# Spline and attention passes of a graph network: VectorE's waits on its own steps move to a second semaphore that is cleared per block

## The chip, the cores and the metric

One core of a Trainium2 chip runs the whole program in one launch. The metric is the device time in microseconds; of before there are three runs and one profiled execution.

## The reference

Four graph layers, each followed by a layer norm, on 6250 nodes of 64 channels and 200000 edges sorted by destination. The change lies in the first two layers:

```python
def _spline_conv(x, src, dst, u, w, root, bias, n_nodes):   # layer 0, twice
    h0 = x @ w[0]
    h1 = x @ w[1]
    uc = u[:, None]
    msg = (1.0 - uc) * h0[src] + uc * h1[src]
    agg = jax.ops.segment_sum(msg, dst, num_segments=n_nodes)
...
    ef = edge_label @ trans_weight                          # layer 1
    node_feat = x[row] * x[col]
    att = jax.nn.sigmoid(_leaky_relu(node_feat @ attention_weight) + _leaky_relu(ef @ edge_attention_weight))
    wef = ef * att
    wnf = x[col] * att
    wsf = x[row] * att
```

Layer 1 sums and maximises these over `row` and over `col`. Layers 2 (graph convolution) and 3 (graph attention) are not touched.

## The kernel before

Each of the 128 partitions holds 1568 consecutive edges (T = 1568 columns), worked through in 98 blocks of B = 16 columns: a loop of IT = 49 turns with two halves, h = 0 and h = 1, each with its own buffers.

`spline_pass` runs twice. In a block GpSimd (POOL) issues 16 indirect DMAs (L520) that gather `rows` from `spline_table`; VectorE (DVE) waits for the 16 landings on `gathered`, makes the messages with two whole-block operations (L675, L677), runs a segmented sum through 16 small dependent steps (L683), builds one-hot tables of the next block for TensorE (L646 and L647 in the first pass only; L649, L650 in both), and reads the rank that TensorE counted (L695, L697). ScalarE copies the next block's indices (`stage_index`) once the second of these steps is done, so POOL is allowed to gather one block ahead of VectorE. SP stores `run` when the last step is done.

`attention_pass` runs once. Per block POOL issues 16 gathers (L1095) and 16 scatters (L1103), in the order gather of the next block, scatter of this one. VectorE makes `pen` (L1181) and 16 dependent `xdst` steps (L1187) ahead of the landing, then, when `rows` has landed, the score (L1191 to L1200), waits for ScalarE's sigmoid (L1134), writes the message (L1205 to L1210) and runs 32 steps (L1218, L1222), each waiting for the one two before it. The first turn is written out ahead of the loop (`both_halves(0, True)`): there `i` is a Python number, so the waits of its two blocks are constants already.

In both passes one semaphore, `stepped`, counts every VectorE step over the whole pass. `after()` waits on it for VectorE's own step, and ScalarE, TensorE, POOL and SP wait on it for a block's stages. Inside the loop the awaited value depends on `i`: VectorE's sequencer works it out into a register with an instruction of its own ahead of the waiting one (L670 in the spline passes, L1178 in the attention pass). An instruction that has to wait for two semaphores gets a small separate instruction in front that takes the wait written last.

## Time and profile before

| | us |
|---|---|
| median of 3 runs (15460.98 to 15468.31) | 15466.0 |
| the profiled execution | 15468.05 |
| its span, first to last instruction | 15466.3 |
| POOL busy | 10827.4 (70%) |
| DVE busy | 9124.3 (59%) |
| PE busy | 8038.9 (52%) |
| ACT busy | 2678.6 (17%) |

The two spline passes lie between 75 and 4420 us of the span, the attention pass between 4579 and 8650 us. A line of the profile names engine, source line and operation; the source line is that of the kernel before. An engine's idle time is put down to what ended it. POOL's instruction is busy while the descriptors of an indirect DMA are made, not while its data move.

### The profile page before, as it was taken

To read this page: it belongs to the slowest core of one execution; us is meant where nothing else is said; L and a number is where in the kernel's file an instruction comes from. 1 tells how busy PE (TensorE), PEld (TensorE's weight loads), DVE (VectorE), ACT (ScalarE), POOL (GpSimd) and SP (SyncE) were. 2 spreads that over 40 slices of the span, in tenths; PEclk is the share of its full clock that TensorE was granted. 3 is DMA by queue.
4 is the path that set the end of the run, shared out by engine and by line. 5 is a ranking of instruction groups with operands and counts; after the bars stand their busy time and mean duration, and the time that the engine had idled before them with its cause. 6 is when DMAs were issued, how large, how long until landed. Compare 5 with 4: busy or idle time off the path is not lost. (4 is left out here: it accounts for less than half of the span.)

```text
span 15466.3 us, 188390 instructions
## 1 busy us (share of the span) xinstructions
PE 8038.9 (52%) x54366; PEld 5769.7 (37%) x54366; DVE 9124.3 (59%) x20892; ACT 2678.6 (17%) x6925; POOL 10827.4 (70%) x10524
## 2 busy tenths in 40 slices
PE   4444455544431001000100355787787999699997
PEld 4444444444420000000000113786786555444443
DVE  5555554444444444444444696665665777587776
ACT  2222222222210000000000232111111111122222
POOL 6777777777767777777777401677777777588886
PEclk9996555555555555555555565899998999699998
DMA  2222223333323333333333574121121222122222
GB/s 81 71 72 71 72 62 95 102 102 100 103 76 99 94 93 99 94 93 99 94 93 97 196 272 157 38 44 38 42 44 35 48 50 49 27 72 70 73 72 60
DMA packets 631954, 1295.15 MB, mean 84 GB/s; under 512 B 219506, under 2 KB 366135, under 8 KB 606403
## 3 DMA queue, kind: packets, MB, share of 16 engines
q1 hardware_dynamic: 279776, 776.44, 14.5%
q0 software_dynamic: 337792, 456.35, 13.7%
q10 hardware_dynamic: 14337, 61.82, 1.1%
q8 instruction: 17, 0.28, 0.0%
q14 instruction: 32, 0.25, 0.0%
HBM read 623.75 MB, written 671.67 MB: 84 GB/s over the span
## 5 line engine op out<-in xcount | busy, mean ns | idle before, releaser
L520 POOL DMA_INDIRECT rows<-spline_table,index x3136 | 3204.0, 1022 | 1097.0 <-issue 1001.8
L867 POOL DMA_INDIRECT rows<-gcn_table,index x2548 | 2511.8, 986 | 1009.4 <-issue 716.4
L907 PE MATMUL p_slots<-part,one_lo 128*128 128x208 bf16 (+1 forms) x25872 | 2972.5, 278 | 447.0 <-DVE one_lo L925 446.8
L907 PEld LDWEIGHTS p_slots<-part,one_lo 128*128 128x128 bf16 x25872 | 2372.0, 98 | 1046.9 <-DVE one_lo L925 490.1
L1103 POOL DMA_INDIRECT sent<-a_msg,a_place x1568 | 1628.4, 1039 | 478.1 <-issue 477.8
L1157 PE MATMUL a_p_score<-tw_att,a_label 128*128 128x16 f32 x196 | 59.0, 381 | 3633.2 <-DMA a_label_row<-in_label_rows 3633.2
L1095 POOL DMA_INDIRECT a_rows<-att_table,a_index x1568 | 1486.2, 948 | 484.7 <-issue 477.3
L1471 POOL DMA_INDIRECT e_rows<-soft_table,e_index x1176 | 1469.8, 1250 | 375.3 <-issue 328.8
L1513 PE MATMUL e_p_slots<-soft_part,e_one_lo 128*128 128x455 bf16 x8232 | 1652.7, 363 | 0.0
L1157 PEld LDWEIGHTS a_p_score<-tw_att,a_label 128*128 128x128 f32 x196 | 49.2, 311 | 3779.7 <-issue 3779.1
L675 DVE TENSOR_TENSOR msg<-rows,weight 128x1024 f32<-128x1024 f32 x196 | 241.5, 1232 | 1879.9 <-DMA rows<-spline_table,index 1879.9
L1191 DVE TENSOR_TENSOR a_product<-a_rows,a_xdst 128x1024 f32<-128x1024 f32 x98 | 120.1, 1226 | 2070.4 <-DMA a_rows<-att_table,a_index 2070.4
L595 PE MATMUL p_turn<-ident_b,one_lo 128*128 128x128 bf16 x1568 | 242.8, 310 | 1688.8 <-DVE rank L697 1681.6
L1513 PEld LDWEIGHTS e_p_slots<-soft_part,e_one_lo 128*128 128x128 bf16 x8232 | 816.4, 99 | 803.9 <-issue 59.1
L625 PE MATMUL p_look<-seen,lo_tf 128*128 128x49 f32 x3136 | 903.2, 422 | 213.6 <-ACT earlier L546 213.6
L683 DVE SCALAR_TENSOR_TENSOR run<-run,keep,msg 128x65 f32<-128x65 f32 (+1 forms) x3136 | 896.7, 286 | 111.9
L625 PEld LDWEIGHTS p_look<-seen,lo_tf 128*128 128x128 f32 x3136 | 799.1, 319 | 266.4 <-ACT earlier L546 266.4
L954 DVE TENSOR_TENSOR picked<-p_slots,one_hi 128x832 f32<-128x832 f32 (+1 forms) x588 | 685.0, 1165 | 308.4 <-PE p_slots L907 302.1
L595 PEld LDWEIGHTS p_turn<-ident_b,one_lo 128*128 128x128 bf16 x1568 | 159.7, 141 | 1714.3 <-issue 1706.9
L957 DVE TENSOR_REDUCE rows<-picked 128x64 f32<-128x832 f32 (+1 forms) x588 | 681.7, 1159 | 10.2
L546 ACT ACTIVATE earlier<-p_same 128x1280 bf16<-128x1280 f32 x392 | 484.9, 1237 | 930.5 <-PE p_same L608 930.5
L607 PE MATMUL p_same<-lo_t 128*128 128x128 bf16 x1568 | 479.1, 306 | 235.3 <-ACT lo_tf L556 235.3
(425 smaller groups left out, 16034.8 us busy)
## 6 DMA issues: line engine op xcount, KB each, us to landing
running_dst<-a_run SPq DMA_DIRECT2D x98, 1600.0 KB
running_src<-s_run SPq DMA_DIRECT2D x98, 1600.0 KB
running<-e_run_rows SPq DMA_DIRECT2D x98, 656.0 KB
s_rows<-sent ACTq DMA_DIRECT2D x98, 584.0 KB, 6.9
keys<-key_rows SPq DMA_DIRECT2D x200, 256.0 KB, 3.3
running<-run SPq DMA_DIRECT2D x98, 520.0 KB
rows<-spline_table,index POOLq DMA_INDIRECT x3136
running<-run SPq DMA_DIRECT2D x98, 512.0 KB
```

Of the source, the lines that this page charges most:

```text
L520: pool.indirect_dma_start(out=rows[h][:, k, :], out_offset=None, in_=table, in_offset=offsets(index[h][:, k:k + 1])).then_inc(gathered[h], 16)
L546: nc.scalar.activation(flat(earlier[q % 2][:]), flat(p_same[:, 0:PAIRS, :]), ACT.Relu).then_inc(same_sb, 1)
L625: nc.tensor.matmul(p_look[:, kk, 0:J], lo_tf[q % 2][:, k, :], seen[q % 2][:], start=True, stop=False)
L683: step(nc.vector.scalar_tensor_tensor(run[h][:, k, :], before, keep[h][:, k:k + 1], msg[h][:, k, :], ALU.mult, ALU.add))
L867: pool.indirect_dma_start(out=rows[h][:, K + k, :], out_offset=None, in_=table, in_offset=offsets(index[h][:, k:k + 1])).then_inc(gathered ...
L907: ins = nc.tensor.matmul(to, one_lo[h][:, q, e:e + P], flat(part[:, q, :, :]), start=q == 0 and part_no == 0, stop=q == CLASSES - 1 and pa ...
L954: step(nc.vector.tensor_tensor(picked[g][:], slots(g), mask, ALU.mult))
L957: step(nc.vector.tensor_reduce(rows[h][:, GROUPS[g], :], picked[g][:], AX.X, ALU.add))
L1095: pool.indirect_dma_start(out=rows[h][:, k, :], out_offset=None, in_=table, in_offset=offsets(index[h][:, k:k + 1])).then_inc(gathered[h], 16)
L1103: pool.indirect_dma_start(out=sent, out_offset=offsets(place[h][:, k:k + 1]), in_=msg[h][:, k, 0:SENT], in_offset=None).then_inc(scattered ...
L1471: pool.indirect_dma_start(out=rows[h][:, K + k, :], out_offset=None, in_=table, in_offset=offsets(index[h][:, k:k + 1])).then_inc(gathered ...
L1513: ins = nc.tensor.matmul(p_slots[g][:, k, 0:Z * WIDE_CLASS], one_lo[h][:, q, e:e + P], flat(part[:, q, :, :]), start=q == 0 and part_no == ...
```

## The change

`stepped` keeps only the steps that another engine waits for: in a spline block the second message step (USED) and the last step, so 2 counts a block; in an attention block the score (SCORED), the places (PLACED) and the last step, so 3. All other VectorE steps count on a new semaphore, `linked`, which VectorE clears at the end of each block; `after()` waits on it for a plain constant. Each block begins with a wait on `stepped` for the end of the block before, which takes a register. The diff, cut to its core:

```diff
-    per = 2 + B + 2 * count + 4 * rank
+    USED, per, INIT = 1, 2, 8
+    LINKS = B + 1 + 2 * count + 3 * rank
...
-        stepped = sem("stepped")
+        stepped, linked = sem("stepped"), sem("linked")
...
-                    act.wait_ge(stepped, INIT + per * n - (per - 2))
+                    act.wait_ge(stepped, INIT + per * (n - 1) + USED)
...
-                    n = [0]
-
-                    def step(ins):
-                        ins.then_inc(stepped, 1)
-                        n[0] += 1
+                    n, links = 2 * i + h, [0]
+
+                    def link(ins):
+                        ins.then_inc(linked, 1)
+                        links[0] += 1
 
                     def after():
 
-                        dve.wait_ge(stepped, INIT + per * (2 * i + h) + n[0])
+                        dve.wait_ge(linked, links[0])
 
                     dve.wait_ge(staged[h], i + 1)
 
                     dve.wait_ge(gathered[h], 16 * B * (i + 1))
-                    step(nc.vector.tensor_tensor(msg[h][:, :, 0:C], rows[h][:, :, C:2 * C], spread(weight[h][:], C), ALU.mult))
+
+                    dve.wait_ge(stepped, INIT + per * n)
+                    link(nc.vector.tensor_tensor(msg[h][:, :, 0:C], rows[h][:, :, C:2 * C], spread(weight[h][:], C), ALU.mult))
...
                     after()
-                    step(nc.vector.tensor_tensor(msg[h][:, :, 0:C], msg[h][:, :, 0:C], rows[h][:, :, 0:C], ALU.add))
+                    nc.vector.tensor_tensor(msg[h][:, :, 0:C], msg[h][:, :, 0:C], rows[h][:, :, 0:C], ALU.add).then_inc(stepped, 1)
 
                     dve.wait_ge(stored[h], 16 * (1 + len(cleared)) * i + 16)
+                    dve.wait_ge(stepped, INIT + per * n + USED)
                     for k in range(B):
                         before = run[h][:, k - 1, :] if k else run[1 - h][:, B - 1, :]
-                        after()
-                        step(nc.vector.scalar_tensor_tensor(run[h][:, k, :], before, keep[h][:, k:k + 1], msg[h][:, k, :], ALU.mult, ALU.add))
+                        if k:
+                            after()
+                        link(nc.vector.scalar_tensor_tensor(run[h][:, k, :], before, keep[h][:, k:k + 1], msg[h][:, k, :], ALU.mult, ALU.add))
...
+                        dve.wait_ge(counted, 1 + B * n)
+                    one_hots(1 - h, link)
+
+                    dve.wait_ge(looked, Q * (n + 1))
+                    link(nc.vector.tensor_tensor(picked[:], p_look[:, :, 0:J], one_hi[h][:], ALU.mult))
+                    assert links[0] == LINKS, links
+                    after()
+                    dve.sem_clear(linked)
+                    nc.vector.tensor_reduce(edge["rank"][:, bass.ds(n * B + ranked, RANKED)], picked[:], AX.X, ALU.add).then_inc(stepped, 1)
...
-    per = 1 + B + 11 + 2 * B
+    SCORED, PLACED, per = 1, 2, 3
+    LINKS = 1 + B + 4 + 5 + 2 * B - 1
...
-                act.wait_ge(stepped, INIT + per * (2 * i + h) + 1 + B + 5)
+                act.wait_ge(stepped, INIT + per * (2 * i + h) + SCORED)
...
                     def after(back=0):
 
-                        dve.wait_ge(stepped, INIT + per * (2 * i + h) + n[0] - back)
+                        dve.wait_ge(linked, links[0] - back)
...
                     dve.wait_ge(staged[h], i + 1)
-                    step(nc.vector.tensor_scalar(pen[h][:], keep[h][:], BIG, -BIG, ALU.mult, ALU.add))
+
+                    dve.wait_ge(stepped, INIT + per * n)
+                    link(nc.vector.tensor_scalar(pen[h][:], keep[h][:], BIG, -BIG, ALU.mult, ALU.add))
...
-                        after()
-                        step(nc.vector.scalar_tensor_tensor(xdst[h][:, k, :], before, keep[h][:, k:k + 1], begun[h][:, k, :], ALU.mult, ALU.add))
+                        if k:
+                            after()
+                        link(nc.vector.scalar_tensor_tensor(xdst[h][:, k, :], before, keep[h][:, k:k + 1], begun[h][:, k, :], ALU.mult, ALU.add))
 
                     dve.wait_ge(gathered[h], 16 * B * (i + 1))
                     after()
-                    step(nc.vector.tensor_tensor(product[:], rows[h][:, :, 0:C], xdst[h][:], ALU.mult))
+                    link(nc.vector.tensor_tensor(product[:], rows[h][:, :, 0:C], xdst[h][:], ALU.mult))
...
+                    link(nc.vector.scalar_tensor_tensor(label_score[h][:], label_score[h][:], 0.01, label_score[h][:], ALU.mult, ALU.max))
                     after()
-                    step(nc.vector.tensor_tensor(score[h][:], score[h][:], label_score[h][:], ALU.add))
...
+                    nc.vector.tensor_tensor(score[h][:], score[h][:], label_score[h][:], ALU.add).then_inc(stepped, 1)
...
-                    after(1)
+                    after()
...
-                        step(nc.vector.scalar_tensor_tensor(run[h][:, k, SUMS:RUN], before[:, SUMS:RUN], pen[h][:, k:k + 1],
-                                                            msg[h][:, k, IN0:WIDE], ALU.add, ALU.max))
-                    assert n[0] == per, n
+                        top = nc.vector.scalar_tensor_tensor(run[h][:, k, SUMS:RUN], before[:, SUMS:RUN], pen[h][:, k:k + 1],
+                                                             msg[h][:, k, IN0:WIDE], ALU.add, ALU.max)
+                        if k + 1 < B:
+                            link(top)
+                        else:
+                            top.then_inc(stepped, 1)
+                    assert links[0] == LINKS, links
+
+                    dve.wait_ge(linked, LINKS)
+                    dve.sem_clear(linked)
```

How this moves instructions on VectorE. The names are `rows`, `msg`, `run` of a spline pass with a number for the pass; ISA and REGISTER_ALU are instructions of the sequencer alone.

First spline pass, half 0, from the top of the loop to the second of the 16 small steps, before:

```order
L674 REGISTER_ALU [waits staged0_486]
L675 TENSOR_TENSOR msg_486<-rows_486,weight_486 128x16x64 [waits gathered0_486]
L670 ISA
L677 TENSOR_TENSOR msg_486<-msg_486,rows_486 128x16x64 [waits stepped486]
L679 ISA
L670 REGISTER_ALU [waits stored0_486]
L683 SCALAR_TENSOR_TENSOR run_486<-run_486,keep_486,msg_486 128x65 [waits stepped486]
L670 REGISTER_ALU
L683 SCALAR_TENSOR_TENSOR run_486<-run_486,keep_486,msg_486 128x65 [waits stepped486]
```

The landing is awaited by L675 itself, and each small step has a register instruction ahead of it. In the changed kernel:

```order
L674 REGISTER_ALU [waits staged0_486]
L676 ISA [waits gathered0_486]
L677 TENSOR_TENSOR msg_486<-rows_486,weight_486 128x16x64 [waits stepped486]
L679 TENSOR_TENSOR msg_486<-msg_486,rows_486 128x16x64 [waits linked486]
L681 ISA
L682 REGISTER_ALU [waits stored0_486]
L687 SCALAR_TENSOR_TENSOR run_486<-run_486,keep_486,msg_486 128x65 [waits stepped486]
L687 SCALAR_TENSOR_TENSOR run_486<-run_486,keep_486,msg_486 128x65 [waits linked486] x15
```

The wait for the landing moves from the first message step to an instruction of the sequencer in front of it, which works out the value for `stepped`; the register instructions between the small steps are gone.

The same pass, half 1, from the step before the rank to the second message step, before:

```order
L695 TENSOR_TENSOR picked<-p_look,one_hi_486 128x392 [waits looked486]
L670 REGISTER_ALU
L697 ISA [waits stepped486]
L697 TENSOR_REDUCE rank<-picked 128x8
L675 TENSOR_TENSOR msg_486<-rows_486,weight_486 128x16x64 [waits gathered1_486,staged1_486]
L670 ISA
L677 TENSOR_TENSOR msg_486<-msg_486,rows_486 128x16x64 [waits stepped486]
```

Nothing stands between the rank's reduction (L697) and the first message step of the next half (L675). Changed:

```order
L697 TENSOR_TENSOR picked<-p_look,one_hi_486 128x392 [waits looked486]
L700 ISA [waits linked486]
L701 ISA
L701 TENSOR_REDUCE rank<-picked 128x8
L676 REGISTER_ALU [waits gathered1_486,staged1_486]
L677 TENSOR_TENSOR msg_486<-rows_486,weight_486 128x16x64 [waits stepped486]
L679 TENSOR_TENSOR msg_486<-msg_486,rows_486 128x16x64 [waits linked486]
```

A register instruction now stands in front of the first message step and has the waits for the landing and for the staged buffers; ahead of the rank's reduction stands the clearing of `linked`.

Attention pass, inside the loop, half 0, from the last `xdst` step to the score, before:

```order
L1187 SCALAR_TENSOR_TENSOR a_xdst<-a_xdst,a_keep,a_begun 128x64 [waits a_stepped]
L1189 REGISTER_ALU
L1178 REGISTER_ALU [waits a_gathered0]
L1191 TENSOR_TENSOR a_product<-a_rows,a_xdst 128x1024 [waits a_stepped]
L1178 REGISTER_ALU
L1193 TENSOR_REDUCE a_score<-a_product 128x16 [waits a_stepped]
```

The landing is awaited by a register instruction, the score's first step (L1191) comes behind it. Changed:

```order
L1193 SCALAR_TENSOR_TENSOR a_xdst<-a_xdst,a_keep,a_begun 128x64 [waits a_linked] x15
L1195 REGISTER_ALU
L1197 TENSOR_TENSOR a_product<-a_rows,a_xdst 128x1024 [waits a_linked,a_gathered0]
L1199 TENSOR_REDUCE a_score<-a_product 128x16 [waits a_linked]
L1201 SCALAR_TENSOR_TENSOR a_score<-a_score 128x16 [waits a_linked]
```

Here the register instruction that had the wait for the landing is gone, and the first score step has it itself.

## Rows read from the trace of the kernel before

**Rows 1.** Waits, longest in total: us, times, longest one.
```profile
DVE a_product L1191 <- DMA a_rows<-att_table,a_index: 2070.4, 98, 21.8
...
DVE msg L675 <- DMA rows<-spline_table,index: 1879.9, 196, 20.6
...
POOL rows L520 <- issue: 1001.8, 3134, 2.2
...
POOL sent L1103 <- issue: 477.8, 1567, 0.3
```
**Rows 2.** Timeline of VectorE, one block of the first spline pass: start, us.
```profile
2005.30 1.24 DVE L675 TENSOR_TENSOR msg<-rows,weight 128x1024 f32<-128x1024 f32 x1 [8.23 <-DMA rows<-spline_table,index]
...
2012.87 2.29 DVE L646 TENSOR_TENSOR at_lo<-iota,dst_lo 128x2048 bf16<-128x2048 f32 x1
2015.08 0.97 DVE L647 TENSOR_TENSOR at_hi<-iota,dst_hi 128x784 bf16<-128x784 f32 x1
...
2017.10 0.56 DVE L650 TENSOR_TENSOR one_hi<-iota,hi 128x392 bf16<-128x392 f32 x1
```
**Rows 3.** Timeline of POOL beside it.
```profile
2012.79 0.98 POOL L520 DMA_INDIRECT rows<-spline_table,index  x1 [0.30 <-issue]
2014.08 1.90 POOL L520 DMA_INDIRECT rows<-spline_table,index  x1 [0.30 <-issue]
2016.28 1.72 POOL L520 DMA_INDIRECT rows<-spline_table,index  x1 [0.30 <-issue]
```
**Rows 4.** Timeline of VectorE and POOL, attention pass, one block's message.
```profile
5041.36 1.23 DVE L1205 TENSOR_TENSOR a_msg<-a_xdst,a_att 128x1024 f32<-128x1024 f32 x1 [0.28 <-ACT a_att L1134]
...
5041.76 1.67 POOL L1103 DMA_INDIRECT sent<-a_msg,a_place  x1 [0.30 <-issue]
```
**Rows 5.** Timeline of VectorE: the xdst chain with constants, then in the loop.
```profile
4615.48 5.10 DVE L1187 SCALAR_TENSOR_TENSOR a_xdst<-a_xdst,a_keep,a_begun 128x64 f32<-128x64 f32 x16
...
5011.27 5.10 DVE L1187 SCALAR_TENSOR_TENSOR a_xdst<-a_xdst,a_keep,a_begun 128x64 f32<-128x64 f32 x16
```
**Rows 6.** VectorE by line: count | busy us, mean ns | idle us before.
```profile
L677 DVE TENSOR_TENSOR msg<-msg,rows 128x1024 f32<-128x1024 f32 x196 | 240.1, 1225 | 6.7
...
L697 DVE TENSOR_REDUCE rank<-picked 128x392 f32 x196 | 110.0, 561 | 28.5 <-DVE picked L695 15.7
L695 DVE TENSOR_TENSOR picked<-p_look,one_hi 128x392 f32<-128x392 f32 x196 | 109.9, 561 | 0.0
```
**Rows 7.** Single source lines, sequencer instructions: ns min/median/max, first and last.
```profile
L697 DVEq FUSED_REGOPS  x196: 46/60/82, 112.6 to 4409.7; - x196
...
L1178 DVEq ALU_OP  x4800: 40/40/45, 4640.2 to 8623.6; - x192
```
**Rows 8.** Timeline, second spline pass: two message steps, the next block's, POOL beside.
```profile
3591.97 1.30 DVE L675 TENSOR_TENSOR msg<-rows,weight 128x1024 f32<-128x1024 f32 x1 [9.87 <-DMA rows<-spline_table,index]
...
3592.01 0.94 POOL L520 DMA_INDIRECT rows<-spline_table,index  x1 [0.30 <-issue]
...
3612.43 1.23 DVE L675 TENSOR_TENSOR msg<-rows,weight 128x1024 f32<-128x1024 f32 x1 [9.96 <-DMA rows<-spline_table,index]
...
3299.06 1.22 DVE L675 TENSOR_TENSOR msg<-rows,weight 128x1024 f32<-128x1024 f32 x1 [9.86 <-DMA rows<-spline_table,index]
...
3299.11 1.99 POOL L520 DMA_INDIRECT rows<-spline_table,index  x1 [0.30 <-issue]
...
3320.73 1.23 DVE L675 TENSOR_TENSOR msg<-rows,weight 128x1024 f32<-128x1024 f32 x1 [11.25 <-DMA rows<-spline_table,index]
```
**Rows 9.** Timeline, attention loop: least and greatest lag of L1191 behind a POOL issue.
```profile
5411.00 1.24 DVE L1191 TENSOR_TENSOR a_product<-a_rows,a_xdst 128x1024 f32<-128x1024 f32 x1 [21.21 <-DMA a_rows<-att_table,a_index]
...
5410.98 0.98 POOL L1103 DMA_INDIRECT sent<-a_msg,a_place  x1 [0.30 <-issue]
...
5868.45 1.23 DVE L1191 TENSOR_TENSOR a_product<-a_rows,a_xdst 128x1024 f32<-128x1024 f32 x1 [21.72 <-DMA a_rows<-att_table,a_index]
...
5868.23 0.98 POOL L1103 DMA_INDIRECT sent<-a_msg,a_place  x1 [0.30 <-issue]
```

More of the change, by code:

```diff
@@ L687, in _ @@
                     if count:
-                        dve.wait_ge(counted, 1 + B * (2 * i + h))
-                    if count or rank:
-                        one_hots(1 - h, step)
-                    if rank:
-                        dve.wait_ge(looked, Q * (2 * i + h + 1))
-                        step(nc.vector.tensor_tensor(picked[:], p_look[:, :, 0:J], one_hi[h][:], ALU.mult))
-                        after()
-                        step(nc.vector.tensor_reduce(edge["rank"][:, bass.ds((2 * i + h) * B + ranked, RANKED)], picked[:], AX.X, ALU.add))
-                    assert n[0] == per
+                        dve.wait_ge(counted, 1 + B * n)
[6 more added lines that the diff above has]
+                    nc.vector.tensor_reduce(edge["rank"][:, bass.ds(n * B + ranked, RANKED)], picked[:], AX.X, ALU.add).then_inc(stepped, 1)
             dve.wait_ge(stepped, INIT + per * 2 * IT)
@@ L1055, in attention_pass @@
         INIT = 2 * per
-        PLACED = 1 + B + 11
         PRODUCTS = B * C // 512
@@ L1169, in both_halves, with link @@
                 for h in range(2):
-                    n = [0]
-                    def step(ins):
-                        ins.then_inc(stepped, 1)
-                        n[0] += 1
+                    n, links = 2 * i + h, [0]
+                    def link(ins):
+                        ins.then_inc(linked, 1)
+                        links[0] += 1
                     def after(back=0):
-                        dve.wait_ge(stepped, INIT + per * (2 * i + h) + n[0] - back)
+                        dve.wait_ge(linked, links[0] - back)
                     dve.wait_ge(staged[h], i + 1)
-                    step(nc.vector.tensor_scalar(pen[h][:], keep[h][:], BIG, -BIG, ALU.mult, ALU.add))
+                    dve.wait_ge(stepped, INIT + per * n)
+                    link(nc.vector.tensor_scalar(pen[h][:], keep[h][:], BIG, -BIG, ALU.mult, ALU.add))
                     dve.wait_ge(loaded[h], 48 * (i + 1))
@@ L1190, in both_halves @@
                     after()
-                    step(nc.vector.tensor_tensor(product[:], rows[h][:, :, 0:C], xdst[h][:], ALU.mult))
+                    link(nc.vector.tensor_tensor(product[:], rows[h][:, :, 0:C], xdst[h][:], ALU.mult))
                     after()
-                    step(nc.vector.tensor_reduce(score[h][:], product[:], AX.X, ALU.add))
+                    link(nc.vector.tensor_reduce(score[h][:], product[:], AX.X, ALU.add))
                     after()
-                    step(nc.vector.scalar_tensor_tensor(score[h][:], score[h][:], 0.01, score[h][:], ALU.mult, ALU.max))
@@ L1197, in both_halves @@
-                    dve.wait_ge(activated, 2 * (2 * i + h) + 1)
-                    step(nc.vector.scalar_tensor_tensor(label_score[h][:], label_score[h][:], 0.01, label_score[h][:], ALU.mult, ALU.max))
+                    link(nc.vector.scalar_tensor_tensor(score[h][:], score[h][:], 0.01, score[h][:], ALU.mult, ALU.max))
+                    dve.wait_ge(activated, 2 * n + 1)
+                    link(nc.vector.scalar_tensor_tensor(label_score[h][:], label_score[h][:], 0.01, label_score[h][:], ALU.mult, ALU.max))
@@ L1206, in both_halves @@
-                    step(nc.vector.tensor_tensor(msg[h][:, :, LABEL0:IN0], label_row[h][:], spread(att[h][:], LABELS), ALU.mult))
-                    step(nc.vector.tensor_tensor(msg[h][:, :, EF0:WIDE], p_label[h][:], spread(att[h][:], C), ALU.mult))
-                    step(nc.vector.tensor_tensor(msg[h][:, :, IN0:EF0], rows[h][:, :, C:2 * C], spread(att[h][:], C), ALU.mult))
-                    step(nc.vector.tensor_copy(msg[h][:, :, KEY], key[h][:]))
-                    step(nc.vector.tensor_tensor(place[h][:], rows[h][:, :, 2 * C], rank[h][:], ALU.add))
+                    link(nc.vector.tensor_tensor(msg[h][:, :, OUT0:LABEL0], xdst[h][:], spread(att[h][:], C), ALU.mult))
@@ new lines, in both_halves @@
+                    link(nc.vector.tensor_tensor(msg[h][:, :, LABEL0:IN0], label_row[h][:], spread(att[h][:], LABELS), ALU.mult))
+                    link(nc.vector.tensor_tensor(msg[h][:, :, EF0:WIDE], p_label[h][:], spread(att[h][:], C), ALU.mult))
+                    link(nc.vector.tensor_tensor(msg[h][:, :, IN0:EF0], rows[h][:, :, C:2 * C], spread(att[h][:], C), ALU.mult))
+                    link(nc.vector.tensor_copy(msg[h][:, :, KEY], key[h][:]))
+                    nc.vector.tensor_tensor(place[h][:], rows[h][:, :, 2 * C], rank[h][:], ALU.add).then_inc(stepped, 1)
@@ L1217, in both_halves @@
                             after(1)
-                        step(nc.vector.scalar_tensor_tensor(run[h][:, k, 0:SUMS], before[:, 0:SUMS], keep[h][:, k:k + 1],
+                        link(nc.vector.scalar_tensor_tensor(run[h][:, k, 0:SUMS], before[:, 0:SUMS], keep[h][:, k:k + 1],
                                                             msg[h][:, k, LABEL0:EF0], ALU.mult, ALU.add))
```

7 lines of the change are left out of this document (2 added, 5 removed).

## Prediction, made before the changed kernel ran

> **What bounds the kernel now.** I read the waits first, then the timelines of single blocks, engines side by side. In the waits [rows 1] VectorE stands idle for landings of gathers: 1879.9 us before 196 spline blocks (9.6 a block), 2070.4 us before 98 attention blocks (21.1 a block). POOL, which issues those gathers, waits in its lists for nothing but the pause between two issues. So POOL's issues pace all three passes, and VectorE's small steps, the ones the change aims at, end long before the next landing. A VectorE step that becomes 0.1 us shorter there only lengthens a wait.
>
> But VectorE is not off the path entirely. A free issue takes 0.94 to 0.98 us and 0.30 of pause [rows 3]. The next row there took 1.90 us, and beside it stands L646, a two-input operation on 128 partitions, from 2012.87 for 2.29 us [rows 2]: the issue started inside L646 at 2014.08 and ended at 2015.98, 0.90 after L647's start at 2015.08. The issue of 2016.28 took 1.72 and ended 0.90 after L650's start at 2017.10. An issue that starts while such an operation runs makes no progress until the operation ends. POOL then goes on from an instant that VectorE sets, not from its own beat. The attention pass has the same with L1205: the issue of 5041.76 took 1.67 [rows 4]. I compared the end of such held issues with the first message step (L675) in all spline blocks: their distance is the same within 0.02 us. So a block's time is a constant, plus the delay from the landing to VectorE's first step on it, plus VectorE's steps up to the one that holds POOL. That is the handle by which 0.1 us at VectorE reaches the end.
>
> **The links between small steps: nothing.** The register instruction ahead of each small step goes. It takes 40 ns on the sequencer (L1178, 4800 of them) [rows 7], but runs while the step before is still busy. The kernel shows both versions side by side: the attention pass's first turn is written with constants, and 16 xdst steps took 5.10 us there (4615.48); in the loop, with registers, they took 5.10 too (5011.27) [rows 5]. The cover is the step itself, 5.10/16 = 0.32 us a link; without it 0.04 to 0.11 would be added at every link. Clearing `linked`, the extra wait at a block's end and one more instruction before the rank cost some 0.1 to 0.2 a block; they lie under the 9.6 and 21.1 us of waiting. TensorE and ScalarE hear of a block's last step that much later; VectorE waits 0.0 for TensorE's count at L695 [rows 6] and POOL's gather runs a block ahead, so I cost this at nothing. Without that cover it would be 0.2 x 294 = 59 us.
>
> **Spline: the first message step comes later.** In half 0 the wait for the landing goes from L675 to a sequencer instruction in front of it, which must then run after the landing. What does an instruction between a wait and its operation cost? L697 has one just so: its idle time is 28.5/196 = 0.145 us, that of L677, whose register work is done beforehand, 6.7/196 = 0.034 [rows 6]. The difference is 0.111. In half 1 the one in front is the shorter kind, 40 instead of 60 ns [rows 7], so 0.09. The lower bound is the instruction's own 0.04; the upper is 0.111 for both. I take 0.11 and 0.09, since L697 is the same pattern. With 98 blocks of each half: 98 x 0.11 + 98 x 0.09 = +19.6 us.
>
> A smaller term goes the other way. Whether an issue is held depends on which started first, with a sharp edge: an issue that began 0.04 behind L675 was free (3592.01: 0.94), one 0.05 behind was held (3299.11: 1.99) [rows 8]. In some 160 such pairs the edge lies at 0.044 to 0.045 without an exception. Three of the 196 spline blocks are held so; the block with the held issue ran from 3299.06 to 3320.73, 21.67, against 20.46 for that from 3591.97 to 3612.43 [rows 8]: +1.21. With L675 coming 0.1 later these three issues get in before it: 3 x 1.21 = -3.6. Spline: +16.0.
>
> **Attention: the score comes earlier, and gets in POOL's way.** Here the reverse is done: the register instruction with the wait goes, and the score's first step (L1191 now) waits for the landing itself. In the 96 blocks of the loop that is 0.09 less, 96 x 0.09 = -8.6 us. (The two peeled blocks had constants already.) But L1191 is a two-input operation too, and starts close behind an issue: over the 96 blocks its lag behind the last POOL issue runs from 0.02 (5411.00 and 5410.98) to 0.22 (5868.45 and 5868.23) [rows 9]. Moved 0.09 earlier, a block whose lag was under 0.046 has its issue starting more than 0.044 behind the step, and it is held. I counted 13 of 96 under 0.046. At the spline's price for one, 13 x 1.21 = +15.7. Attention: +7.1.
>
> By the row, then, only those 13 issues are held, since an issue up to 0.044 late still goes through. The Trainium skill (page "SBUF — State Buffer", section "Who interferes with whom") says that a VectorE instruction with two SBUF inputs contends with a GpSimd instruction that reads SBUF, and that, where the two contend for the shared ports, whoever issues first has them for its whole length and the other blocks fully. The trace agrees on the blocking (1.99 against 0.94) [rows 8]; read strictly, the page leaves no 0.044 of grace, which is the second rival below. The same section infers that such an operation would not stall descriptor generation; the held issues of this trace say otherwise.
>
> **The sum.** 16.0 + 7.1 = +23 us on the profiled 15468.05, so 15491; the median of the three runs is 2 under the profiled execution, hence 15489. Bounds: at 0.04 an instruction, spline 196 x 0.04 - 3.6 = +4.2 and attention 96 x -0.04 = -3.8 with hardly a block held: +0.4, 15466. At 0.11, spline 196 x 0.111 - 3.6 = +18.2, attention -10.6 and 28 blocks (lag under 0.066) held, +33.9: +41, 15507.
>
> **Rivals.** (1) Nothing arrives: the sequencer does its register work while it waits, or POOL's pauses swallow 0.1 us. For it: the idle numbers are of another line than the moved ones. Against: the fixed distance between step and held issue. 15466. (2) Slower: an issue is held as soon as VectorE has started first, without the 0.044. Then all attention blocks with a lag under 0.09 are hit, 48 of 96: 48 x 1.21 = +58, with +16.0 and -8.6 +65, 15531. Against it: the edge of [rows 8]. It ends above no-change from some 20 held blocks on (16.0 - 8.6 + 20 x 1.21 = 31.6). (3) The 0.09 of the attention pass is gained and no issue is held, since later blocks shift with it and keep their lag: 16.0 - 8.6 = +7, 15473. (4) Faster: waits on constants let the small steps follow closer, as the kernel means them to. If each of 16 spline links lost its gap (0.034 at L677 [rows 6], so 0.6 for 16) and VectorE's chain up to L646 became 0.6 us shorter, POOL's restart would come 196 x 0.6 = 118 us earlier: 15348. Against it stand the equal 5.10 us [rows 5].
>
> **How the numbers follow.** The forecast with its bounds has 0.55, rival 1 0.20, rival 2 0.10, rival 3 0.10, rival 4 0.05. The forecast's own range is 15470 to 15503. A measurement of this kernel can tell about 0.2%, 31 us, from no change: 15435 to 15497 is "same". The forecast lies within it by 8 us, so about a quarter of its 0.55 passes the line; with rival 2 that makes slower 0.23. Rivals 1 and 3 are "same", with the rest of the forecast 0.73. Faster is rival 4, less a smaller version of it: 0.04. The range 15458 to 15508 takes in the forecast with both bounds and rivals 1 and 3, and leaves out rivals 2 and 4.
>
> **What the changed profile would show.** The 16 small steps at the same cadence (5.1 us for 16): right on the links; nearer 4.5, and rival 4 holds. The idle time before the first message step of each block about as long as before, but its start some 0.1 later behind the POOL issue beside it, spline blocks 0.1 longer each (by the count of 196 this alone is 20 us over 75 to 4420) and no issue of 2 us beside that step. In the attention pass blocks either 0.09 shorter or 1.2 longer, with about 13 issues of some 2 us beside the score's first step; about 48 of them say rival 2, none says rival 3. It would be wrong if the landing itself moves (its queue works 0.1 us faster or slower), if an issue held by L1205 or L646 falls on the other side of its edge by the shift, or if the late start of TensorE and ScalarE reaches VectorE after all.

## The result and the profile after

The changed kernel takes 15495.2 us (median of 20 runs, 15487.7 to 15501.2), the kernel before 15469.2 (20 runs): ratio 1.0017, interval 1.0011 to 1.0023, 26 us more. Forecast were 15489 and +23.

The answers to [rows 1], the longest waits after:

```profile
DVE a_product L1197 <- DMA a_rows<-att_table,a_index: 2058.9, 98, 22.8
DVE msg L677 <- DMA rows<-spline_table,index: 1881.4, 196, 20.7
...
POOL rows L520 <- issue: 1002.0, 3134, 2.2
...
POOL sent L1106 <- issue: 478.1, 1568, 0.3
```

VectorE's waits are nearly as long as they were (1879.9 and 2070.4 before), and POOL still waits for nothing. The time is in POOL's busy time instead. The groups by line of POOL, before and after (count, then busy us, mean ns, idle us):

```profile
L520 POOL DMA_INDIRECT rows<-spline_table,index x3136 | 3204.0, 1022 | 1097.0 <-issue 1001.8 <-ACT index L538 95.2
...
L1103 POOL DMA_INDIRECT sent<-a_msg,a_place x1568 | 1628.4, 1039 | 478.1 <-issue 477.8 <-DVE a_run L1222 0.3
L1095 POOL DMA_INDIRECT a_rows<-att_table,a_index x1568 | 1486.2, 948 | 484.7 <-issue 477.3 <-ACT a_index L1126 7.1 <-DVE a_run L1218 0.3
```

```profile
L520 POOL DMA_INDIRECT rows<-spline_table,index x3136 | 3220.1, 1027 | 1097.0 <-issue 1002.0 <-ACT index L538 95.0
...
L1106 POOL DMA_INDIRECT sent<-a_msg,a_place x1568 | 1638.2, 1045 | 478.1 <-issue 478.1
L1098 POOL DMA_INDIRECT a_rows<-att_table,a_index x1568 | 1486.4, 948 | 484.7 <-issue 477.5 <-ACT a_index L1129 7.2
```

The spline gathers are 16.1 us busier (3204.0 to 3220.1), their idle time is the same 1097.0. In the attention pass the gathers are unchanged, the scatters 9.8 us busier (1628.4 to 1638.2). From first to last message step the first spline pass went from 2148.9 to 2157.9 us, the second from 2014.0 to 2021.6; the attention pass, from its third to its last block, from 3945.3 to 3955.8.

How a delay at VectorE becomes busy time at POOL, in a block of the second spline pass after the change (VectorE and POOL, start and us):

```profile
2706.99 0.94 POOL L520 DMA_INDIRECT rows<-spline_table,index  x1 [0.30 <-issue]
...
2707.23 1.23 DVE L677 TENSOR_TENSOR msg<-rows,weight 128x1024 f32<-128x1024 f32 x1 [10.06 <-DMA rows<-spline_table,index]
...
2708.24 1.03 POOL L520 DMA_INDIRECT rows<-spline_table,index  x1 [0.30 <-issue]
...
2708.49 1.22 DVE L679 TENSOR_TENSOR msg<-msg,rows 128x1024 f32<-128x1024 f32 x1
...
2709.58 0.95 POOL L520 DMA_INDIRECT rows<-spline_table,index  x1 [0.30 <-issue]
...
2709.75 5.10 DVE L687 SCALAR_TENSOR_TENSOR run<-run,keep,msg 128x64 f32<-128x64 f32 x16
...
2710.84 0.98 POOL L520 DMA_INDIRECT rows<-spline_table,index  x1 [0.30 <-issue]
...
2712.12 0.98 POOL L520 DMA_INDIRECT rows<-spline_table,index  x1 [0.30 <-issue]
```

The first message step (L677) starts 0.24 behind the issue of 2706.99. The next issue, 1.25 after that one, starts inside L677, which ends at 2708.46; it takes 1.03 instead of 0.94. The one behind it meets the end of L679 and takes 0.95. The next four stand beside the 16 small steps (L687) and take 0.98 each; they start 1.28 apart, which is the time of four small steps (5.10/4). In a block of the kernel before, where the lag is 0.04, the same issues take 0.94:

```profile
2717.51 0.94 POOL L520 DMA_INDIRECT rows<-spline_table,index  x1 [0.30 <-issue]
2717.55 1.22 DVE L675 TENSOR_TENSOR msg<-rows,weight 128x1024 f32<-128x1024 f32 x1 [9.96 <-DMA rows<-spline_table,index]
...
2718.76 0.94 POOL L520 DMA_INDIRECT rows<-spline_table,index  x1 [0.30 <-issue]
...
2720.07 5.10 DVE L683 SCALAR_TENSOR_TENSOR run<-run,keep,msg 128x64 f32<-128x64 f32 x16
...
2721.25 0.94 POOL L520 DMA_INDIRECT rows<-spline_table,index  x1 [0.30 <-issue]
...
2722.50 0.94 POOL L520 DMA_INDIRECT rows<-spline_table,index  x1 [0.30 <-issue]
```

Over the blocks of the second pass (without one in seven, in which POOL pauses some 2 us beside the message steps in either kernel, and without the two with a held issue before) the median lag of the step behind the issue went from 0.05 to 0.17. Their 16 issues take 0.10 us a block more: 0.03 at the end of the first message step, under 0.01 at the second, and 0.06 beside the small steps. In the first pass it is 0.04, 0.01 and 0.06. So more than half of the delay enters POOL beside the small steps. Sorted by the lag, the 16 issues of a block of the second pass after the change sum to 15.56 us at a lag of 0.08 to 0.11, 15.59 at 0.11 to 0.15, 15.64 at 0.15 to 0.20 and 15.69 above. In the kernel before they sum to 15.49 or 15.50 at every lag from -0.044 (the issue behind the step) to 0.05, and to 15.58 and 15.64 in its few blocks at 0.11 to 0.15 and 0.15 to 0.20: at the same lag, the two kernels pay the same.

The links, VectorE by line (busy us and mean ns, then idle us before them):

```profile
L683 DVE SCALAR_TENSOR_TENSOR run<-run,keep,msg 128x65 f32<-128x65 f32 (+1 forms) x3136 | 896.7, 286 | 111.9
```

```profile
L687 DVE SCALAR_TENSOR_TENSOR run<-run,keep,msg 128x65 f32<-128x65 f32 (+1 forms) x3136 | 896.2, 286 | 111.9
...
L701 DVE TENSOR_REDUCE rank<-picked 128x392 f32 x196 | 109.9, 561 | 45.7 <-DVE picked L697 45.7
L697 DVE TENSOR_TENSOR picked<-p_look,one_hi 128x392 f32<-128x392 f32 x196 | 109.5, 559 | 0.0
```

The 16 small steps wait as long on constants (L687) as on registers (L683): 111.9 us over 3136, to the tenth. In the attention loop 16 xdst steps still take 5.10 us (the counterpart of [rows 5]):

```profile
5071.06 5.10 DVE L1193 SCALAR_TENSOR_TENSOR a_xdst<-a_xdst,a_keep,a_begun 128x64 f32<-128x64 f32 x16
```

The clearing shows at L701: 45.7 us of idle time against 28.5, 0.09 a block, with L697's idle time still 0.0.

The other disputed place, the first score step (L1197), in a block where the issue is held:

```profile
4887.35 1.23 DVE L1197 TENSOR_TENSOR a_product<-a_rows,a_xdst 128x1024 f32<-128x1024 f32 x1 [21.27 <-DMA a_rows<-att_table,a_index]
4887.39 2.03 POOL L1106 DMA_INDIRECT sent<-a_msg,a_place  x1 [0.30 <-issue]
```

The issue began 0.049 behind L1197 (unrounded) and took 2.03 instead of 0.98. There are 12 such in the 96 blocks of the loop in this execution. In 36 more the issue began up to 0.044 behind the step and was not held.

### The profile page after: what moved, and what is told of

It reads as the page before. It is cut to its first block and busy times, and to the rows that moved or that the text cites. A ratio compares the mean times of both kernels' runs of the same rounds, so it can differ in the third digit from the quotient of the medians.

```text
span 15497.4 us, 180940 instructions
## 1 busy us (share of the span) xinstructions
PE 8045.1 (52%) x54366; PEld 5771.4 (37%) x54366; DVE 9123.6 (59%) x20892; ACT 2679.5 (17%) x6925; POOL 10858.5 (70%) x10524
## 5 line engine op out<-in xcount | busy, mean ns | idle before, releaser
L520 POOL DMA_INDIRECT rows<-spline_table,index x3136 | 3220.1, 1027 | 1097.0 <-issue 1002.0
L1106 POOL DMA_INDIRECT sent<-a_msg,a_place x1568 | 1638.2, 1045 | 478.1 <-issue 478.1
L677 DVE TENSOR_TENSOR msg<-rows,weight 128x1024 f32<-128x1024 f32 x196 | 240.2, 1225 | 1881.4 <-DMA rows<-spline_table,index 1881.4
L1197 DVE TENSOR_TENSOR a_product<-a_rows,a_xdst 128x1024 f32<-128x1024 f32 x98 | 122.1, 1246 | 2058.9 <-DMA a_rows<-att_table,a_index 2058.9
L687 DVE SCALAR_TENSOR_TENSOR run<-run,keep,msg 128x65 f32<-128x65 f32 (+1 forms) x3136 | 896.2, 286 | 111.9
```

What stands on the lines that cost most here:

```text
L520: pool.indirect_dma_start(out=rows[h][:, k, :], out_offset=None, in_=table, in_offset=offsets(index[h][:, k:k + 1])).then_inc(gathered[h], 16)
L687: link(nc.vector.scalar_tensor_tensor(run[h][:, k, :], before, keep[h][:, k:k + 1], msg[h][:, k, :], ALU.mult, ALU.add))
L1106: pool.indirect_dma_start(out=sent, out_offset=offsets(place[h][:, k:k + 1]), in_=msg[h][:, k, 0:SENT], in_offset=None).then_inc(scattered ...
```

## The experiments

The first four kernels ran on one chip, the next four and the last three on another. Each of these three groups has its own median for the kernel before (15464.3, 15458.3, 15457.3), so differences are to that. The profiled executions of the first three lie 14 to 25 us above the median of their own other runs, and in them every free gather takes 0.946 us instead of 0.944; for those three I go by the timed runs.

**The spline passes alone, the attention pass alone.** The first has the changed `spline_pass` with the `attention_pass` of before, the second the other way round, so each diff is the half of the change that belongs to its function:

```diff
 spline_pass, first run
-                    step(nc.vector.tensor_tensor(msg[h][:, :, 0:C], rows[h][:, :, C:2 * C], spread(weight[h][:], C), ALU.mult))
+                    dve.wait_ge(stepped, INIT + per * n)
+                    link(nc.vector.tensor_tensor(msg[h][:, :, 0:C], rows[h][:, :, C:2 * C], spread(weight[h][:], C), ALU.mult))
...
 attention_pass, second run
-                        dve.wait_ge(stepped, INIT + per * (2 * i + h) + n[0] - back)
+                        dve.wait_ge(linked, links[0] - back)
...
```

> Only the spline passes are changed; the attention pass is that of before. My theory (the landing of the gathers is followed by one more sequencer instruction, and POOL, held by VectorE's two-input operations, passes the delay on): the two spline passes together 16 to 17 us longer than before (2148.9 and 2014.0 us from the first to the last message step), no issue held beside the first message step, the attention pass as before (3945 us from its third to its last block, within 4); total some 16 us above before. Rival (the bookkeeping of the change, such as the clearing and the later start of TensorE and ScalarE, costs the time): the same here. Rival (a shift of everything, such as code loading): the attention pass moves too.

> Only the attention pass is changed. My theory: spline passes as before within 3 us each; the attention pass some 10 us longer than its 3945 us, with 12 issues or so of some 2 us beside the first score step; total some 10 us above before. Rival (no issue held, the score's 0.09 us is gained): the attention pass 9 us shorter. Rival (bookkeeping): longer, but without held issues.

Measured: the spline alone 15482.2, +17.9, ratio 1.0012 (1.0003 to 1.0021), no issue held close behind the start of the first message step. (In the second block of the first pass one issue that starts well inside that step, by 0.24 before and by 0.48 after the change, is held in both; it is not among these.) The attention alone 15465.6, +1.3, ratio 1.0000 (0.9991 to 1.0009), 2 held issues where 12 or so were expected. The spline term is confirmed, the +10 of the attention is not.

**The landing awaited by the first message step again.**

```diff
-                    dve.wait_ge(staged[h], i + 1)
-
-                    dve.wait_ge(gathered[h], 16 * B * (i + 1))
-
                     dve.wait_ge(stepped, INIT + per * n)
+
+                    dve.wait_ge(staged[h], i + 1)
+
+                    dve.wait_ge(gathered[h], 16 * B * (i + 1))
                     link(nc.vector.tensor_tensor(msg[h][:, :, 0:C], rows[h][:, :, C:2 * C], spread(weight[h][:], C), ALU.mult))
```

> The changed kernel, with the spline's wait on the end of the block before written ahead of the two others, so that in half 0 the first message step waits for the landing itself and in half 1 the small separate instruction is in front of it, as before the change; clearing, constants and all counts stay. My theory: landing to first message step 0.02 in half 0 and 0.09 in half 1 as before, the spline passes back within 3 us of 2148.9 and 2014.0, some 3 issues held again, the attention pass as in the changed kernel (3956); total some 16 us under the changed kernel. Rival (bookkeeping): the spline passes stay 16 us longer, the total stays at 15495.

Measured: 15469.1, +4.9, ratio 1.0003 (0.9994 to 1.0012); landing to first step 0.024 in half 0 and 0.123 in half 1 (0.09 was expected there), 3 issues held. All the clearing, counting and constants stay; with 0.11 us taken off behind the landing in half 0 and 0.06 in half 1, +4.9 are left. The changed kernel has +26 and, further below on another chip, +21.9, so 17 to 21 us are gone, for the 16 expected. The rival that the bookkeeping costs them falls.

**The score behind a register instruction again.**

```diff
-                    dve.wait_ge(gathered[h], 16 * B * (i + 1))
                     after()
+                    dve.wait_ge(gathered[h], 16 * B * (i + 1)); dve.wait_ge(stepped, INIT + per * n - 1)
                     link(nc.vector.tensor_tensor(product[:], rows[h][:, :, 0:C], xdst[h][:], ALU.mult))
```

> The changed kernel, with a register instruction put back between the landing and the first score step of the attention pass (it works out the value of one more wait on the counted semaphore that is long met). My theory: landing to first score step 0.11 again in the 96 blocks of the loop, no issue held beside that step, the attention pass back within 4 us of 3945; total some 10 us under the changed kernel. Rival (bookkeeping of the attention pass costs the 10 us): the pass stays at 3956 though no issue is held. Rival (later is always longer): the pass gets 9 us longer still.

Measured: 15490.0, +25.8, ratio 1.0016 (1.0007 to 1.0025). No issue is held, but nothing is won against the changed kernel's +21.9 to +26 either: the attention pass takes 3953.0, not within 4 us of 3945.3. In half 1 the step now comes 0.19 behind the landing, not 0.11, since a further separate wait stands there, and the scatters are 1635.7 us busy, 7 more than before. The expectation of a gain was wrong. 3953.0 is nearer to the 3956 of the rival that the bookkeeping costs the time, but the changed kernel below, with the same bookkeeping and four held issues, takes 3947.8 for this pass. That the later step in half 1 makes the 7.7 us is argued, not shown.

**The changed kernel again**, without an edit, beside the next three.

> The changed kernel once more, beside the others on one chip. If the attention pass costs its 10 us on every chip, the total is 26 us above before and some 12 issues of 2 us stand beside the first score step. If, as the attention pass alone (+1 us) and the kernel with the register put back (no gain) suggest, the number of held issues goes with the chip's landings and costs little here, the total is 18 to 20 above before, the spline part alone.

Measured: 15480.3, +21.9, ratio 1.0014 (1.0005 to 1.0023), with 4 held issues at the score. POOL by line:

```profile
L520 POOL DMA_INDIRECT rows<-spline_table,index x3136 | 3219.7, 1027 | 1097.8 <-issue 1002.5 <-ACT index L538 95.3
...
L1106 POOL DMA_INDIRECT sent<-a_msg,a_place x1568 | 1630.3, 1040 | 478.2 <-issue 478.2
```

The spline gathers are again 15.7 us above before (3219.7), the scatters only 1.9 (1630.3, against 1638.2 in the first profile with 12 held). The number of held issues changes from execution to execution: 12, 2, 8, 4, 6 and 6 in the six profiles with this attention pass.

**One more wait behind the spline's landing.**

```diff
                     dve.wait_ge(gathered[h], 16 * B * (i + 1))
-
+                    dve.wait_ge(stored[h], 16 * (1 + len(cleared)) * i + 16)
                     dve.wait_ge(stepped, INIT + per * n)
```

> The changed kernel with one wait more (long met, on the stored buffer, against a register's value) between the landing and the first message step of the spline passes, so that half 0 has two register instructions behind the landing and half 1 one more wait. My theory: landing to first step about 0.11 longer in half 0 and 0.07 to 0.1 in half 1, the two spline passes together 16 to 21 us longer than in the changed kernel, the total as much above it. Rival (the delay is swallowed by POOL's pauses, the 16 us come from the bookkeeping): no more than 3 us longer.

Measured: 15489.5, 9.2 above the changed kernel beside it. The landing to the first step grew in half 0 only, from 0.138 to 0.234; in half 1 it is 0.167 against 0.180. So 98 x (0.096 - 0.013) = 8 us were to be had, and POOL's spline gathers are 7.1 us busier (3226.8). The size expected was wrong because half 1 did not get later; per 0.1 us the cost is as expected. Here nearly all of it comes at the end of the first message step: beside the small steps the issues take the same 0.97 to 0.985 us as in the changed kernel.

**One input in PSUM, on the kernel before.** VectorE copies the lane numbers once per spline pass, ScalarE writes the attention weights twice.

```diff
+        iota = ctx.enter_context(nc.psum_tensor(f"p_iota{uid}", [P, 512], F32))[:, 0:P]
...
-                    step(nc.vector.tensor_tensor(at_lo[h][:], repeat(sig["iota"][:, 0:P], B), spread(dst_lo[h][:], P), ALU.is_equal))
+                    step(nc.vector.tensor_tensor(at_lo[h][:], repeat(iota[:, 0:P], B), spread(dst_lo[h][:], P), ALU.is_equal))
...
+            nc.vector.tensor_copy(iota, sig["iota"][:]).then_inc(stepped, 1)
...
+        p_att = [ctx.enter_context(nc.psum_tensor(f"a_p_att{h}", [P, 512], F32))[:, 0:B] for h in range(2)]
...
+                nc.scalar.activation(p_att[h], score[h][:], ACT.Sigmoid)
...
-                    step(nc.vector.tensor_tensor(msg[h][:, :, OUT0:LABEL0], xdst[h][:], spread(att[h][:], C), ALU.mult))
+                    step(nc.vector.tensor_tensor(msg[h][:, :, OUT0:LABEL0], xdst[h][:], spread(p_att[h], C), ALU.mult))
```

> The kernel before, with the lane numbers that the one-hot operations compare against copied to PSUM once per spline pass, and a second copy of the attention weights written to PSUM by ScalarE, read by the message operations. These operations then have one input in SBUF and one in PSUM. My theory: POOL's issues beside them are no longer held and stay near 0.94 to 0.98 us, POOL runs free: first spline pass 1.7 us a block shorter (some 165 us), second 0.4 a block (some 35), attention 0.5 to 0.7 a block (50 to 70); total some 250 us under before. Rival (the long issues are POOL's own, or DMA's, not VectorE's doing): no change.

Measured: 15177.4 against 15458.3, 281 us less, ratio 0.9819 (0.9806 to 0.9832). The one-hot step L647 (L646 before) takes its 2.29 as in [rows 2], and POOL passes through it:

```profile
1269.53 0.99 POOL L521 DMA_INDIRECT rows<-spline_table,index  x1 [0.30 <-issue]
1269.61 2.29 DVE L647 TENSOR_TENSOR at_lo<-p_iota,dst_lo 128x2048 bf16<-128x2048 f32 x1
1270.82 0.94 POOL L521 DMA_INDIRECT rows<-spline_table,index  x1 [0.30 <-issue]
```

The issue of 1270.82 takes 0.94, where the one in [rows 3] took 1.90. The first spline pass is 168 us shorter than before, the second 34, the attention pass 73, against some 165, 35 and 50 to 70 expected. This version beats both kernels.

**The same copies on the changed kernel.**

> The changed kernel with the same copies in PSUM. My theory: VectorE no longer sets POOL's restart, so the register instructions behind the landing cost nothing: spline passes equal to those of the kernel before with the copies within 4 us, the total within 6 us of it (some issues held at the first score step may cost a few us). Rival (the delay reaches the end in another way, by ScalarE's index copy or TensorE): it stays 16 to 26 us above it.

Measured: 15214.3, 37 us above the one before with the copies, so the expectation was wrong by its whole. POOL by line, first with the copies on before, then on the changed kernel:

```profile
L521 POOL DMA_INDIRECT rows<-spline_table,index x3136 | 2997.2, 956 | 1097.3 <-issue 1002.5 <-ACT index L539 94.9
...
L1107 POOL DMA_INDIRECT sent<-a_msg,a_place x1568 | 1554.0, 991 | 478.0 <-issue 477.7 <-DVE a_place L1215 0.3
```

```profile
L521 POOL DMA_INDIRECT rows<-spline_table,index x3136 | 3013.9, 961 | 1097.4 <-issue 1002.5 <-ACT index L539 94.9
...
L1110 POOL DMA_INDIRECT sent<-a_msg,a_place x1568 | 1571.7, 1002 | 478.0 <-issue 477.7 <-DVE a_place L1221 0.3
```

The spline gathers differ by 16.7 us although no one-hot operation holds an issue any more. One place where the delay enters is the first message step:

```profile
1267.08 0.94 POOL L521 DMA_INDIRECT rows<-spline_table,index  x1 [0.30 <-issue]
...
1267.32 1.22 DVE L680 TENSOR_TENSOR msg<-rows,weight 128x1024 f32<-128x1024 f32 x1 [6.65 <-DMA rows<-spline_table,index]
...
1268.33 1.02 POOL L521 DMA_INDIRECT rows<-spline_table,index  x1 [0.30 <-issue]
```

L680 starts 0.24 behind an issue, the next one takes 1.02: the first message step itself holds it. On average over the blocks without a pause this makes 0.03 us, the second message step 0.01, and the four issues beside the small steps 0.05 to 0.06 together. Of the 17.7 us at the scatters, 9 held issues make some 10; the rest is 0.08 us a block, spread over issues that stand mostly beside the small steps there.

**Later, but past an issue.** If only the lag behind POOL's issue counts, a longer delay must help. VectorE sums 896 landed values a partition, whose result nothing uses, before the first message step of the changed kernel:

```diff
...
+                    link(nc.vector.tensor_reduce(late[:], rows[h][:, :, 0:56], AX.X, ALU.add)); after()
                     link(nc.vector.tensor_tensor(msg[h][:, :, 0:C], rows[h][:, :, C:2 * C], spread(weight[h][:], C), ALU.mult))
```

> The changed kernel, in whose spline passes VectorE does one more operation after the landing, a row sum of 896 elements with one input (about 1.09 us by its size, plus 0.03), whose result nothing uses, before the first message step. That step then starts 1.12 us later, which is 0.13 less than POOL's beat of 1.25. My theory (the end of the message steps holds the next issue by as much as the first one lags behind POOL's issue; only the phase against POOL counts): the lag behind the issue beside it falls from 0.17 to 0.2 to about 0.05, the spline passes together get some 20 us shorter than in the changed kernel although VectorE starts 1.12 us later, less 1.2 us for each issue that is now held (a few). Rival (each delay from landing to first step is added to the block): 196 x 1.12 = 220 us longer. Second rival (the delay lies under the wait for the next landing, only bookkeeping counts): no change.

Measured: 15463.9, 16.4 under the changed kernel's 15480.3 (before had 15458.3 there and 15457.3 here), ratio to before 1.0006 (0.9996 to 1.0016). A block of the second pass:

```profile
2861.18 1.09 DVE L678 TENSOR_REDUCE late<-rows 128x16 f32<-128x896 f32 x1 [8.73 <-DMA rows<-spline_table,index]
...
2862.26 0.94 POOL L521 DMA_INDIRECT rows<-spline_table,index  x1 [0.30 <-issue]
2862.30 1.22 DVE L679 TENSOR_TENSOR msg<-rows,weight 128x1024 f32<-128x1024 f32 x1
...
2863.51 0.94 POOL L521 DMA_INDIRECT rows<-spline_table,index  x1 [0.30 <-issue]
2863.56 1.22 DVE L681 TENSOR_TENSOR msg<-msg,rows 128x1024 f32<-128x1024 f32 x1
```

The step L679 begins 0.04 behind the issue of 2862.26, and both issues beside the message steps take 0.94. The gathers are busy 3199.7 us:

```profile
L521 POOL DMA_INDIRECT rows<-spline_table,index x3136 | 3199.7, 1020 | 1097.1 <-issue 1002.2 <-ACT index L539 94.9
```

VectorE starts 1.12 us later in each of 196 blocks, and POOL's gathers are 20 us less busy than in the changed kernel (3219.7). Both rivals fall. Three issues are held close behind the start of the step. 26 more, in the blocks in which POOL pauses, are held some 0.5 inside it; before and in the changed kernel these 26 are held by the second message step.

**The score on the edge and past it.** The same with 912 and with 1104 values in the attention pass:

```diff
...
+                    link(nc.vector.tensor_reduce(late[:], rows[h][:, :, 0:57], AX.X, ALU.add)); after()
                     link(nc.vector.tensor_tensor(product[:], rows[h][:, :, 0:C], xdst[h][:], ALU.mult))
...
+                    link(nc.vector.tensor_reduce(late[:], rows[h][:, :, 0:69], AX.X, ALU.add)); after()
```

> The changed kernel, in whose attention pass VectorE does one more operation of the same kind (912 elements, 1.11 us) after the landing, ahead of the first score step, which so starts 1.14 us later, some 0.15 ahead of POOL's beat there (1.29). My theory: the step now starts before POOL's next issue by more than 0.044 in most of the 98 blocks, 60 to 90 issues of 1.9 to 2.0 us beside it, the attention pass 65 to 110 us longer. Rival (each delay is added): 112 us longer without held issues. Second rival (hidden under the 21 us of waiting): no change.

> As the one before with 1104 elements (1.30 us), so that the first score step starts 1.34 us later, some 0.05 behind POOL's next issue. My theory: hardly an issue is held, the attention pass is within 6 us of the changed kernel's or a few us shorter, although VectorE starts later still than in the run before. Rival (each delay is added): 130 us longer. If the second rival of the run before holds, no change here either.

Measured: on the edge 15579.0, ratio 1.0079 (1.0061 to 1.0097); past it 15478.7, ratio 1.0014 (1.0004 to 1.0024), as the changed kernel. A block of each, in the order of the two:

```profile
4851.11 1.10 DVE L1198 TENSOR_REDUCE a_late<-a_rows 128x16 f32<-128x912 f32 x1 [20.85 <-DMA a_rows<-att_table,a_index]
...
4852.25 1.23 DVE L1199 TENSOR_TENSOR a_product<-a_rows,a_xdst 128x1024 f32<-128x1024 f32 x1
4852.47 1.84 POOL L1107 DMA_INDIRECT sent<-a_msg,a_place  x1 [0.30 <-issue]
```

```profile
4846.64 1.30 DVE L1198 TENSOR_REDUCE a_late<-a_rows 128x16 f32<-128x1104 f32 x1 [19.71 <-DMA a_rows<-att_table,a_index]
4847.86 0.96 POOL L1107 DMA_INDIRECT sent<-a_msg,a_place  x1 [0.30 <-issue]
4847.97 1.22 DVE L1199 TENSOR_TENSOR a_product<-a_rows,a_xdst 128x1024 f32<-128x1024 f32 x1
4849.12 0.95 POOL L1107 DMA_INDIRECT sent<-a_msg,a_place  x1 [0.31 <-issue]
```

On the edge the issue starts 0.22 inside L1199 and takes 1.84; 93 of the loop's 96 blocks are so. Past the edge the issue is there first and takes 0.96. The scatters by line:

```profile
L1107 POOL DMA_INDIRECT sent<-a_msg,a_place x1568 | 1730.8, 1104 | 478.1 <-issue 478.1
```

```profile
L1107 POOL DMA_INDIRECT sent<-a_msg,a_place x1568 | 1629.8, 1039 | 478.1 <-issue 478.1
```

0.2 us more delay saves 100 us; the scatters are 101 us less busy. The expectation had 65 to 110 us and 60 to 90 held issues for the first and no cost for the second. The first one's time would also come near the 112 us of the rival that each delay is simply added; the held issues and the second one decide against it.

## Why the prediction was right, point by point

**The links: nothing.** Right, 111.9 us of idle time on either side.

**The first message step later: right.** Forecast were 0.11 and 0.09; landing to step went from 0.023 to 0.138 (first pass) and 0.145 (second) in half 0, and from 0.093 to 0.181 in half 1. The sum of +19.6 less 3.6 for three held issues gave +16.0; none of these three is held after, POOL's spline gathers are 16.1 us busier, and the spline alone timed at +17.9.

**Where the delay reaches POOL: the place was wrong, and the sum partly luck.** The text let VectorE set POOL's restart at L646, L647 and L650, and made a block's time a constant plus VectorE's delay. With these operations made harmless the spline passes still differ by 16.7 us, and with 1.12 us more delay they got shorter. The delay is in POOL's issues before those operations come: less than half at the end of the message steps, the rest beside the small steps, which the text did not count among what holds POOL. The message step holds an issue once it lags far enough (0.09 at a lag of 0.24, nothing at 0.04). Why the issues beside the small steps take 0.98 is only argued: they keep step with every fourth of them, and no run changed those steps alone. The sum came out because the slope between lags of 0.05 and 0.2, nearly 1 us for 1 us, happens to be that of the text. The one-hot operations and the messages of the attention pass hold issues too, but by nearly the same in both kernels: the copies took off 281 us before and 266 in the changed kernel. Whether their hold would hand the delay on by itself, without the smaller ones, no run shows.

**The attention: right in kind, not settled in size.** 13 held issues were forecast for 96 blocks, 12 were there in the first profile, with +9.8 at the scatters for +7.1. But other executions held 2 to 8, the pass alone timed at +1.3, and a repeat showed +1.9 at the scatters. The gain of a block without a held issue is smaller than the 0.09 forecast: its 32 issues sum to 31.77 us on average before and to 31.74 or 31.75 in the four profiles with this attention pass that lie near their median and have free gathers of 0.944, so 0.02 to 0.04 is won. A block with a held issue sums to 32.90 or 32.91, 1.1 more. So 96 x 0.03 = 3 us are won and 1.1 to 1.2 lost for each held issue; three balance it. What decides how many an execution holds was not traced. How much of the 26 us is the attention's, from 1 to 10, stays open.

**The rivals.** Rival 1 (nothing arrives) falls by the spline alone and by the landing put back. Rival 2 (held as soon as VectorE is first) falls by the 36 issues that began up to 0.044 late and took 0.98; had it held, 48 blocks would have paid. Rival 3 (no held issue) falls by the profile after; with few held issues the attention comes nearer to it in size, but no execution gains its 8.6 us. Rival 4 (closer links) falls by the idle times.

**The bookkeeping: nothing.** Right: the clearing adds 0.09 at L701, and with it all left in, the landing put back alone takes off 17 to 21 us.

The Trainium skill (page "SBUF — State Buffer", section "Who interferes with whom") says that a VectorE instruction with at most one input in SBUF does not contend with GpSimd outside the two-port modes. The runs agree: the same 2.29 us of one-hot work with one input in PSUM leaves an issue at 0.94 that took 1.90 beside two SBUF inputs.

## What to carry to other kernels

Where one engine paces a pass and a second one can hold it, look at the phase between the two before shortening waits of the second: here 0.1 us more cost 16 us, 1.12 us more won them back, and 0.2 us around an edge made 100 us. An instruction for a register behind a wait for data cost 0.09 to 0.12 us each time, ahead of it or between running steps nothing; so order waits so that the one that ends last stands on the working instruction itself, and see in the trace whether it does (in half 1 of the reordered spline it did not, and 0.123 was left). And before tuning waits at all, ask what holds the pacing engine: one input moved to PSUM was worth ten times what the change cost.

## What was not expected of the hardware

The edge is one of starts, and it costs the other side too: where a POOL issue starts 0.02 to 0.044 behind a two-input step and is not held, the step itself takes 1.29 us instead of 1.23 (16 blocks of the attention pass after), and 1.25 to 1.27 where the two start within 0.02. And issues get longer even beside steps of 0.29 us: beside the 16 of the first spline pass they average 0.98 to 0.985 after the change and 0.95 to 0.985 before, instead of 0.944.
